# A two-layer attention and expert network: the store is issued one step sooner, ahead of the context's load, and the last steps are written out

### What is the reference?

```python
# x, ctx: (32, 128, 128); per tile t of 32: q rows from x[t], keys and values from ctx[t]
def L0_xattn(q, k, v):                      # stage a
    Q, K, V = heads16(q @ W_q.T), heads16(k @ W_k.T), heads16(v @ W_v.T)     # 16 heads of 8
    Q, K = apply_rope(Q, cos, sin), apply_rope(K, cos, sin)
    attn = softmax(einsum('bhqd,bhkd->bhqk', Q, K) / sqrt(8))
    return merge(einsum('bhqk,bhkd->bhqd', attn, V)) @ W_o.T

def L0_ffn(x):                              # stage b
    x_norm = x * rsqrt(mean(x * x) + 1e-5) * norm_w
    q = (x_norm @ wq).reshape(B, T, 8, 2, 128)
    sim = einsum('bthpd,hkpd->pbthk', q, keys)                               # 8 heads, 2 x 32 keys
    s1, i1 = top_k(sim[0], 16); s2, i2 = top_k(sim[1], 16)
    final_scores, final_idx = top_k(s1[:, None] + s2[None, :], 16)           # of 256 pair sums
    hidden = gelu(x_norm . expert_down[final_idx]) * relu(final_scores)      # 1024 experts
    return sum(hidden * expert_up[final_idx])

def L1_xattn(x, ctx):                       # stage c
    Q, K, V = x @ Wq.T + bq, ctx @ Wk.T + bk, ctx @ Wv.T + bv
    # head h attends to every s-th key, s = (1, 2, 4, 8)[h % 4]; scale 1/sqrt(8)
    return concat(softmax(Q_h @ K_h[::s].T * scale) @ V_h[::s]) @ Wo.T + bo

def L1_ffn(lhs, rhs):                       # stage d
    q_lhs, q_rhs = round(lhs / lhs_scale), round(rhs / rhs_scale)            # scale = amax / 127
    return (q_lhs @ q_rhs) * lhs_scale * rhs_scale

x = x + L0_xattn(layernorm(x), ctx, ctx)
x = x + L0_ffn(layernorm(x))
x = x + L1_xattn(layernorm(x), ctx)
x = x + L1_ffn(layernorm(x), rhs)
```

### What was edited?

In SyncE's loop the store moves in front of the context's load and is called for tile s-7 where it was called for tile s-8: `store(t)` is now issued in the step before. The loops of TensorE, ScalarE, GpSimd and VectorE end at step 32 where they ran to step 40, and the steps 32 to 39 are written out as a list of calls for each engine. The lists hold the same pieces as the loops would have issued, in an order of their own (on GpSimd `pair_sums(31, 0)` and `pair_sums(31, 1)` stand ahead of `pairs_of_largest(31)`, for instance), and in TensorE's list 20 calls of `warm(4)`, each two 128x128x128 products of ones into the upper half of H that nothing reads. Each piece on TensorE is given in `by` the event to wait for before it writes its PSUM bank, where it chose that event itself.

```diff
@@ SyncE
             for s in range(STEPS):
                 at(s + 2, load_x)
+
+                at(s - 8 + 1, store)
                 at(s + 2, load_ctx)
-                at(s - 8, store)
@@ TensorE
-            for s in range(5, STEPS):
+            for s in range(5, 32):
                 at(s - 5, experts, 3)
...
+            experts(27, 3)
+            weights(29, 0, by=("c_kbd_ready", 29))
+            experts(27, 4)
...
+            weights_c(28, 0, by=("a_ot_ready", 32))
+            warm(4, by=("b_cg_ready", 60))
+            warm(4, by=("b_cg_ready", 60))
+            hidden(30, 0)
+            rows_b(31, by=("x2_ready", 30))
+            weigh_c(28, 0, by=("c_ptcopy", 57))
+            weights_c(28, 1, by=("c_v_ready", 30))
+            product_d(26, by=("x1_ready", 32))
+            similarities(31, by=("b_xst_ready", 32))
+            weigh_c(28, 1)
+            warm(4, by=("b_cg_ready", 60))
+            rows_c(29, by=("d_out_ready", 27))
...
+            weights_c(31, 0, by=("x3_ready", 31))
+            warm(4, by=("b_cg_ready", 64))
+            weights_c(31, 1, by=("d_yqt_ready", 30))
+            weigh_c(31, 0, by=("c_ptcopy", 63))
+            weigh_c(31, 1)
+            warm(4, by=("b_cg_ready", 64))
+            output_rows_c(31, by=("d_out_ready", 30))
+            warm(4, by=("b_cg_ready", 64))
+            output_c(31, by=("c_o_ready", 32))
+            warm(4, by=("b_cg_ready", 64))
+            warm(4, by=("b_cg_ready", 64))
+            warm(4, by=("b_cg_ready", 64))
+            warm(4, by=("b_cg_ready", 64))
+            rows_d(30, by=("c_ptcopy", 64))
+            product_d(30, by=("c_ot_ready", 32))
+            rows_d(31, by=("d_yqt_ready", 31))
+            product_d(31, by=("d_out_ready", 31))
@@ GpSimd
-            for s in range(5, STEPS):
+            for s in range(5, 32):
...
+            pair_sums(30, 7)
+            pair_sums(31, 0)
+            pair_sums(31, 1)
+            pairs_of_largest(31)
...
```

More of the change, by code:

```diff
@@ L709, in _ @@
                 at(s - 4, experts, 2)
+            experts(27, 3)
+            weights(29, 0, by=("c_kbd_ready", 29))
+            experts(27, 4)
+            weights(29, 1, by=("x3_ready", 26))
+            weigh(29, 0, by=("a_ptcopy", 117))
+            weights(29, 2, by=("a_exp", 119))
+            weigh(29, 1)
+            experts(27, 5)
+            weights(29, 3, by=("a_exp", 120))
+            weigh(29, 2)
+            scores_c(26, by=("a_exp", 118))
+            weigh(29, 3)
+            experts(27, 6)
@@ new lines, in _ @@
+            experts(27, 7, (0,))
+            heads_back_a(29, by=("a_ptcopy", 119))
+            experts(27, 7, (1,))
+            values_c(27, by=("a_ptcopy", 120))
+            output_rows_a(29, by=("a_ptcopy", 118))
+            feed_forward(27, by=("a_o_ready", 30))
+            output_a(29, by=("a_ht_ready", 30))
+            weights_c(26, 0, by=("a_ot_ready", 30))
+            product_d(24, by=("x1_ready", 30))
+            weights_c(26, 1, by=("c_v_ready", 28))
+            hidden(28, 0)
@@ new lines, in _ @@
+            weigh_c(26, 0, by=("c_ptcopy", 53))
+            rows_b(29, by=("x2_ready", 28))
+            similarities(29, by=("b_xst_ready", 30))
+            rows_a(30, by=("c_ptcopy", 54))
+            weigh_c(26, 1)
+            project_a(30, by=("xct_ready", 31))
+            rows_c(27, by=("d_out_ready", 25))
+            hidden(28, 1)
+            output_rows_c(26, by=("c_xt_ready", 28))
+            rows_d(25, by=("a_rope_ready", 31))
+            queries_c(27, by=("b_here_ready", 30))
@@ new lines, in _ @@
+            experts(28, 0, (0,))
+            values_a(30, by=("c_o_ready", 27))
+            experts(28, 0, (1,))
+            keys_c(29, by=("c_ot_ready", 27))
+            experts(28, 1)
+            scores(30, by=(("c_exp", 54), ("c_qt_ready", 28), ("d_yqt_ready", 26)))
+            output_c(26, by=("a_vready", 31))
+            experts(28, 2)
+            experts(28, 3)
+            weights(30, 0, by=("c_kbd_ready", 30))
+            experts(28, 4)
+            weights(30, 1, by=("x3_ready", 27))
@@ new lines, in _ @@
+            scores_c(27, by=("a_exp", 122))
+            weigh(30, 0, by=("a_ptcopy", 121))
+            weights(30, 2, by=("a_exp", 123))
+            weigh(30, 1)
+            weights(30, 3, by=("a_exp", 124))
+            experts(28, 5)
+            weigh(30, 2)
+            weigh(30, 3)
+            experts(28, 6)
+            heads_back_a(30, by=("a_ptcopy", 123))
+            experts(28, 7, (0,))
+            experts(28, 7, (1,))
+            values_c(28, by=("a_ptcopy", 124))
+            output_rows_a(30, by=("a_ptcopy", 122))
@@ new lines, in _ @@
+            feed_forward(28, by=("a_o_ready", 31))
+            output_a(30, by=("a_ht_ready", 31))
+            hidden(29, 0)
+            product_d(25, by=("x1_ready", 31))
+            hidden(29, 1)
+            weights_c(27, 0, by=("a_ot_ready", 31))
+            rows_b(30, by=("x2_ready", 29))
+            weights_c(27, 1, by=("c_v_ready", 29))
+            similarities(30, by=("b_xst_ready", 31))
+            weigh_c(27, 0, by=("c_ptcopy", 55))
+            rows_c(28, by=("d_out_ready", 26))
@@ new lines, in _ @@
+            rows_a(31, by=("c_ptcopy", 56))
+            weigh_c(27, 1)
+            project_a(31, by=("xct_ready", 32))
+            output_rows_c(27, by=("c_xt_ready", 29))
+            experts(29, 0, (0,))
+            queries_c(28, by=("b_here_ready", 31))
+            rows_d(26, by=("a_rope_ready", 32))
+            experts(29, 0, (1,))
+            values_a(31, by=("c_o_ready", 28))
+            experts(29, 1)
+            keys_c(30, by=("c_ot_ready", 28))
+            scores(31, by=(("c_exp", 56), ("c_qt_ready", 29), ("d_yqt_ready", 27)))
@@ new lines, in _ @@
+            output_c(27, by=("a_vready", 32))
+            experts(29, 2)
+            experts(29, 3)
+            weights(31, 0, by=("c_kbd_ready", 31))
+            experts(29, 4)
+            weights(31, 1, by=("x3_ready", 28))
+            weigh(31, 0, by=("a_ptcopy", 125))
+            scores_c(28, by=("a_exp", 126))
+            experts(29, 5)
+            weights(31, 2, by=("a_exp", 127))
+            experts(29, 6)
+            weights(31, 3, by=("a_exp", 128))
+            weigh(31, 1)
@@ new lines, in _ @@
+            weigh(31, 2)
+            weigh(31, 3)
+            experts(29, 7, (0,))
+            values_c(29, by=("a_ptcopy", 128))
+            heads_back_a(31, by=("a_ptcopy", 127))
+            experts(29, 7, (1,))
+            output_rows_a(31, by=("a_ptcopy", 126))
+            feed_forward(29, by=("a_o_ready", 32))
+            output_a(31, by=("a_ht_ready", 32))
+            weights_c(28, 0, by=("a_ot_ready", 32))
+            warm(4, by=("b_cg_ready", 60))
+            warm(4, by=("b_cg_ready", 60))
@@ new lines, in _ @@
+            output_rows_c(28, by=("c_xt_ready", 30))
+            hidden(30, 1)
+            experts(30, 0, (0,))
+            experts(30, 0, (1,))
+            queries_c(29, by=("b_here_ready", 32))
+            output_c(28, by=("c_o_ready", 29))
+            experts(30, 1)
+            rows_d(27, by=("c_ptcopy", 58))
+            experts(30, 2)
+            scores_c(29, by=("c_exp", 58))
+            experts(30, 3)
+            experts(30, 4)
+            keys_c(31, by=("c_ot_ready", 29))
+            experts(30, 5)
@@ new lines, in _ @@
+            experts(30, 6)
+            experts(30, 7, (0,))
+            values_c(30, by=("d_yqt_ready", 28))
+            experts(30, 7, (1,))
+            weights_c(29, 0, by=("x3_ready", 29))
+            feed_forward(30, by=("c_qt_ready", 30))
+            hidden(31, 0)
+            product_d(27, by=("c_kbd_ready", 32))
+            hidden(31, 1)
+            weights_c(29, 1, by=("c_v_ready", 31))
+            weigh_c(29, 0, by=("c_ptcopy", 59))
+            weigh_c(29, 1)
+            experts(31, 0, (0,))
@@ new lines, in _ @@
+            warm(4, by=("b_gelu", 64))
+            warm(4, by=("b_gelu", 64))
+            rows_c(30, by=("d_out_ready", 28))
+            rows_d(28, by=("c_ptcopy", 60))
+            queries_c(30, by=("x2_ready", 31))
+            experts(31, 0, (1,))
+            output_rows_c(29, by=("c_xt_ready", 31))
+            experts(31, 1)
+            experts(31, 2)
+            scores_c(30, by=("c_exp", 60))
+            experts(31, 3)
+            values_c(31, by=("d_yqt_ready", 29))
+            product_d(28, by=("c_ot_ready", 30))
@@ new lines, in _ @@
+            output_c(29, by=("c_o_ready", 30))
+            experts(31, 4)
+            experts(31, 5)
+            experts(31, 6)
+            experts(31, 7, (0,))
+            experts(31, 7, (1,))
+            feed_forward(31, by=("c_qt_ready", 31))
+            weights_c(30, 0, by=("x3_ready", 30))
+            weights_c(30, 1, by=("c_v_ready", 32))
+            warm(4, by=("b_cg_ready", 64))
+            weigh_c(30, 0, by=("c_ptcopy", 61))
+            rows_c(31, by=("d_out_ready", 29))
```

(367 more changed lines are left out.)

### What does the profiler show before the change?

How to read it: one execution, slowest core, us unless ns; L and a number is a source line. 1 busy time by engine, 2 the same in 40 slices (tenths; PEclk the granted TensorE clock), 3 DMA queues, 4 the chain that set the end, 5 groups by cost and what they waited for, 6 DMA issues and landing times.

```text
span 1107.2 us, 24245 instructions
## 1 busy us (share of the span) xinstructions
PE 931.1 (84%) x7424; PEld 763.0 (69%) x7424; DVE 933.8 (84%) x3459; ACT 730.1 (66%) x2274; POOL 705.2 (64%) x471
## 2 busy tenths in 40 slices
PE   7777999989888889888789888889888889899886
PEld 6555777767667667666667767667667668677774
DVE  3788999989888888887889888879888889899982
ACT  3555786767667668667567667667676677678453
POOL 1356776777657667666576667576666676677850
PEclk9989998999989999998899899899899998999895
DMA  5000000000000000000000000000000000000000
GB/s 138 6 6 6 6 6 6 6 9 1 9 9 9 8 9 2 7 9 8 9 8 1 9 8 9 8 9 2 8 9 8 9 7 3 11 4 4 4 3 10
DMA packets 20543, 11.20 MB, mean 10 GB/s; under 512 B 3904, under 2 KB 20160, under 8 KB 20288
## 3 DMA queue, kind: packets, MB, share of 16 engines
q1 hardware_dynamic: 19168, 8.08, 2.7%
q10 hardware_dynamic: 1248, 1.57, 0.4%
HBM read 7.54 MB, written 2.10 MB: 9 GB/s over the span
## 4 chain that ended last, share of the span: by engine, by line
DVE 41%; issue 20%; PE 18%; ACT 8%; POOL 6%; DMA 4%; SPq 3%; DVEq 0%; ACTq 0%; POOLq 0%
DVE b_w L1268 13%; POOL b_sum L979 4%; DVE b_crest L1226 4%; PE H L465 4%; DMA out_dram<-d_out 4%; SPq L274 3%; PE M L366 3%; DVE b_ctop L1232 3%; DVE b_rest L1205 3%; DVE c_nmax L1298 3%; DVE a_nmax L1164 3%; ACT a_p L761 2%; ACT a_kbd L752 2%; DVE b_ctop L1219 2%; PE H L456 2%
## 5 line engine op out<-in xcount | busy, mean ns | idle before, releaser
L979 POOL TENSOR_TENSOR b_sum<-b_sim 128x1024 f32<-128x1024 f32 x224 | 496.8, 2234 | 115.2 <-DVE b_w L1268 115.2
L1268 DVE SCALAR_TENSOR_TENSOR b_w<-b_sum,b_thr 128x1024 f32<-128x1024 f32 x224 | 296.0, 1325 | 0.5 <-issue 0.3
L465 PE MATMUL H<-const,b_w 128*128 128x128 f32 x2048 | 289.7, 291 | 5.9 <-DVE b_w L1268 5.8
L465 PEld LDWEIGHTS H<-const,b_w 128*128 128x128 f32 x2048 | 247.0, 151 | 27.7 <-DVE b_w L1268 12.9
L848 ACT ACTIVATE c_p<-SC,c_nmax 128x128 f32<-128x128 f32 (+3 forms) x512 | 109.7, 331 | 48.5 <-DVE c_nmax L1298 48.4
L1007 POOL TENSOR_TENSOR b_cand<-b_rest,b_top 128x256 f32<-128x256 f32 x32 | 49.4, 1543 | 99.8 <-DVE b_rest L1205 99.8
L761 ACT ACTIVATE a_p<-M,a_nmax 128x128 f32<-128x128 f32 x256 | 74.9, 405 | 42.4 <-DVE a_nmax L1164 42.4
L969 POOL TENSOR_TENSOR a_qkt<-a_rope 128x256 f32<-128x256 f32 x32 | 23.4, 730 | 110.4 <-DVE a_rope L1156 110.4
L1355 DVE SCALAR_TENSOR_TENSOR d_out<-PT,d_s,x 128x128 f32<-128x128 f32 x32 | 11.2, 348 | 90.5 <-DMA out_dram<-d_out 86.7
L730 ACT ACT_TABLE_LOAD x64 | 82.1, 1283 | 1.1
L1268 DVE SCALAR_TENSOR_TENSOR b_w<-b_here,b_thr 128x1024 f32<-128x1024 f32 x32 | 82.3, 2571 | 0.0
(11 more groups left out here) (169 smaller groups left out, 2368.0 us busy)
## 6 DMA issues: line engine op xcount, KB each, us to landing
a_x<-in_x_dram SPq DMA_DIRECT2D x32, 64.0 KB, 2.0
out_dram<-d_out SPq DMA_DIRECT2D x32, 64.0 KB, 1.8
a_ctx<-in_ctx_dram SPq DMA_DIRECT2D x64, 8.0 KB, 1.6
raw<-in_L_ffn_wq_dram ACTq DMA_DIRECT2D x1, 1024.0 KB, 5.8
a_ctx<-in_ctx_dram SPq DMA_DIRECT2D x32, 32.0 KB, 2.0
a_ctx<-in_ctx_dram SPq DMA_DIRECT2D x32, 16.0 KB, 1.7
raw<-n_L_ffn_expert_down_dram SPq DMA_DIRECT2D x1, 512.0 KB, 5.1
up_sb<-in_L_ffn_expert_up_dram SPq DMA_DIRECT2D x1, 512.0 KB, 5.0
```

The lines of the kernel that those rows point to most:

```text
L465: last = pe.matmul(H[:, c * P:(c + 1) * P], b_w[:, h % NW, c * P:(c + 1) * P], ident, start=(h == 0 and c % 4 == 0), stop=(h == EH - 1), i ...
L979: pool.tensor_tensor(b_sum[:, (len(THERE) * t + k) % NS, :].rearrange("p (i j) -> p i j", j=NKEY), b_sim[:, t % 2, 2 * h, :].unsqueeze(2). ...
L1268: dve.scalar_tensor_tensor(b_w[:, h % NW, :], of, b_thr[:, t % 2, h:h + 1], of, ALU.is_ge, ALU.mult)\
```

### What were the times without the change?

| what | value |
|---|---|
| median of 3 runs | 1111.87 us (1106.1 to 1112.13) |
| profiled execution: time, span | 1109.03 us, 1107.2 us |
| busy: PE, DVE, ACT, POOL | 931.1, 933.8, 730.1, 705.2 us (84, 84, 66, 64%) |
| mean granted clock of PE | 0.925 |
| 100 to 200 us: DVE busy, PE busy, clock | 96.29 us, 90.14 us, 0.97 |
| 170 to 180 us: DVE busy, PE busy, clock | 7.70 us, 10.00 us, 0.72 |
| 600 to 800 us: DVE busy, PE busy, clock | 169.22 us, 170.60 us, 0.91 |
| 640 to 650 us: DVE busy, PE busy, clock | 5.59 us, 6.39 us, 0.83 |
| 1070 to 1107 us: DVE busy, PE busy, clock | 15.18 us, 25.61 us, 0.68 |
| addition into x3 (line 1318) in three steps in a row | 161.96, 193.10, 221.96 us |

### What happened to the run time?

The kernel now needs 8.5% less time.

The changed kernel took 1015.59 us (median, 1013.71 to 1017.12) beside 1110.18 us for the kernel before: a ratio of 0.9152, with a 95% interval of 0.9118 to 0.9185. The profiled execution has a span of 1015.2 us.

A forecast was written before the change was run, and what follows sets the result against it. The prediction took VectorE to bound the steady steps, standing still for stores. From 1111.9 us it took 82 for the steady steps and 6 for the serial tail, giving about 1024 us, with a range of 1003 to 1052 us.

The forecast's parts named there:

- The wait would vanish in all 22 steps: VectorE's 86.7 us wait for stores ahead of 22 of 32 results should vanish, the store going out once its result is written.
- One step at the full clock: From one addition into x3 to the next, read as 28.9 us just before the waits began, beside 33.1 us after.
- The mean step: Steady steps: counted at 29.3 us, allowing for a step of 31.1 us at a lower clock; 23 times 3.8 is 87 us less.
- The 5 us taken off: Steady steps: 82 us taken instead of 87, as TensorE may run at the low clock more often or a smaller wait appear.
- the steady steps: The 23 steps after the waits began, 762.1 us before the change; 82 us less was predicted for them.
- the last steps: The serial last 120 us: the written-out order and dummy products should give about 6 us.
- How late the store was: SyncE's store: data ready for almost a step; after the change it goes out some 30 us before its buffer is wanted.
- called it harmless: SyncE's queue: the context load the store now precedes waits for a later event than the store, so it isn't delayed.
- The reason given was the clock: Last 120 us: the dummy products keep the clock up where 0.68 was granted, part of the about 6 us.
- The slower end that was feared: Store holds up context load, TensorE waits, dummy products delay tail: some 0.7 us a step, 1128 us; chance of slower 0.02.

### Why was the prediction right, and where its steps were off?

**The main cause.** SyncE issues all transfers in program order. In the kernel before, the store of a result stood behind a context load that waits until TensorE has turned an older context tile, and so it went out two steps (59.7 us for the first) after its result was written, just when VectorE wanted the buffer back. VectorE, the bound of the kernel, stood still for 86.7 us ahead of results 2 to 23. With the store's move alone the kernel took 1019.8 us beside 1109.9, and those waits were gone; with everything but the move it took 1105.5 us, and the 22 waits were still there, 85.1 us in all. That the wait for the buffer did the harm, not the store's place among the loads as such, is shown by a third buffer for the result: with SyncE's order untouched it gave 1019.7 us beside 1110.3.

**The wait would vanish in all 22 steps: right.** One step at the full clock was forecast at 28.9 us from steps ahead of the first wait, and it measured 28.8. The mean step was forecast at 29.3 us and measured 29.15 (670.57 us over 23 steps), which is 91.5 us less; 87 had been worked out and 82 taken. The 5 us taken off for a denser TensorE at the low clock, or for a smaller wait in place of this one, were not due. From 600 to 800 us the granted clock rose from 0.91 to 0.98. A smaller wait did grow, VectorE's for TensorE's products in H, from 1.0 to 6.9 us, but other waits shrank by more. With 1024 us forecast and 1015.6 measured, the steady steps are where the forecast was short, by 9.5 us (82 for 91.5); the last steps were put 2 us too high.

**Why the gain is a little over the wait.** In the 23 steps VectorE's idle time fell from 110.4 to 10.9 us, and its busy time rose from 651.6 to 659.6 us; the difference is the 91.5 us. Of the idle time 86.7 us was the wait for the store. Two other waits shrank with it: one of `a_rope` for TensorE's products, just behind the result (9.1 us in 17 steps before, none after), and one ahead of `a_nmax`, for which the profile names no releaser and which stands 8 us behind the result in the step whose wait ended at 613.1 us (10.8 us in 18 steps, 0.2 after). The growth in busy time is that of one instruction a step, `b_w` from `b_here`, with 2671 ns before and 3007 after; why it takes longer is not shown. The two other waits fit the clock: TensorE stood still for some 3.5 us in each wait for a store, and around the wait that ended at 613.1 us its clock went from 1.00 to 0.59 and then 0.50 in stretches of 3 us. The Trainium skill, in TensorE: Matmul & The Clock Gate, under "HAM oscillation — how this bites in real kernels", describes such a pattern: a wait for a transfer sends the array back to half its clock, and the next products start slow. The trace agrees (1.00 ahead of the wait, 0.50 behind it), though TensorE waits here for VectorE, and only VectorE for the transfer. That the low clock made those two waits was not isolated by a run.

**How late the store was: misread, with no effect on the sum.** The prediction said that its data had been ready for almost a step and that the change would issue it some 30 us before its buffer is wanted. It was two steps; in the kernel after it is issued 2.6 us after its result (593.00 to 595.63 us) and 56 us before the buffer is wanted. The move has two halves that each take off one step: with only the order in the step exchanged the kernel took 1020.7 us (first store 32.4 us after its result), with only the call a step sooner 1021.3 us (31.7 us after). So either half gives nearly all of the steady gain. The prediction held that the store would now wait in front of the context's load, and called it harmless; it hardly waits at all, as the load behind which it stands is set free at the moment its result is written.

**The last steps: 6 us forecast, about 4 measured, and a mixed cause.** With the steps written out and the store left late the kernel took 3.9 us less than the kernel before (1.6 to 6.2), and with the store moved they make the difference between 1019.8 and 1015.6 us; in single profiles the last stretch was 5.8 and 2.9 us shorter. The reason given was the clock. The dummy products do hold it up in the last 20 us (0.66 and 0.95, against 0.50 without). But without them the changed kernel took 1027.4 us, a ratio of 0.9241 against 0.9174 for the store's move with the loops kept: the new order alone is slower than the loops, and the dummy products give back more than that. In the profiles the last stretch took 123.1 us with the loops, 126.6 with the new order alone and 120.3 with both. Up to the last addition into x2 the new order alone lost 6.9 us (93.9 to 100.8) and the dummy products gave 4.5 back; behind it the order gained 3.4 us (29.2 to 25.8) and the dummy products 1.8. These parts hold only some 3.5 of the 7.5 us between the two times. Why the new order needs the dummy products was not settled, nor how much of what they give comes by the clock, as no run took the order apart.

**The slower end that was feared**, at 1128 us with the store holding up the context's load, needed the context to come late. In the profile after TensorE waited for a context load once, for 3.0 us in the first 40 us, and never in the steady steps.

### What carries over to other kernels?

In a queue that issues in program order, ask of each transfer what the one ahead of it waits for: a finished store behind a load that waits for a buffer goes out as late as that buffer comes free, and an exchange of two calls, a call one step sooner or one more buffer each gave the same 8 per cent here. Take the price of such a wait from steps of the same trace that don't have it (28.9 us beside 33.1 here), not from the wait alone, as other waits can come and go with it (19.9 us of them here). The Trainium skill, in DMA: Bandwidth & Descriptors, under "Rules for kernel authors", says to issue a transfer early and to wait for its semaphore late, and these runs agree: issued two steps late, the stores held up VectorE for 86.7 us in all, and issued some 3 us after their results they held up nothing.

### What was not expected of the hardware?

- Up to the x3 addition of tile 3 all these kernels do the same work in the same order on the four compute engines, and in the profiles at the usual clock (all but that of the third buffer) this stretch took between 221.3 and 226.5 us. Single spans differ by some us before the changed code acts, so a change of 3 us isn't read from one of them.
- The clock was worth little in the last chain of this kernel: without the dummy products 0.50 was granted for the last 20 us, with them 0.66 and 0.95, and the stretch from the last addition into x2 to the end was 25.8 and 24.0 us.
